# A graph attention and routed experts kernel on one core: attention and gate in one list of bodies, the experts in the same block

## The chip, the cores and the metric

The kernel runs on one core of a Trainium2 chip. A core has five engines that run side by side and meet at semaphores: TensorE (PE in the profile, its weight loads PEld), VectorE (DVE), ScalarE (ACT), GpSimd (POOL) and SyncE (SP), which here issues DMAs. The metric is the device time of one execution in microseconds, as a median of runs. The profiled execution has times of its own; all rows below are from it.

## What is computed

`x` has 32 graphs of 256 nodes with 128 features. A layer of graph attention with 4 heads is added to it, then a layer of experts in which each row (token) goes to one of 8.

```python
# x: (32, 256, 128), adj: (256, 256)
def gnn(x, adj, W, a):                      # W (4, 128, 32), a (4, 64)
    Wh = einsum('bnf,hfd->bhnd', x, W)
    ei, ej = einsum('bhnd,hd->bhn', Wh, a[:, :32]), einsum('bhnd,hd->bhn', Wh, a[:, 32:])
    e = ei[:, :, :, None] + ej[:, :, None, :]
    e = where(e > 0, e, 0.2 * e)
    att = softmax(where(adj > 0, e, -9e15), axis=-1)
    h = einsum('bhij,bhjd->bhid', att, Wh)  # heads side by side: 128 features
    return elu(h)
def ffn(x, W1, b1, Wg, bg, Wd, bd):         # W1 (128, 512), Wg (512, 8), Wd (8, 512, 128)
    H = gelu(x @ W1 + b1)
    probs = softmax(H @ Wg + bg)
    e = argmax(probs)                       # of each row
    return probs[e] * (H @ Wd[e] + bd[e])
x = x + gnn(layernorm(x), adj, W, a)
x = x + ffn(layernorm(x), W1, b1, Wg, bg, Wd, bd)
```

## The kernel before

The 8192 rows are 64 tiles of 128 rows. Four tiles, so two graphs, are a group: 16 groups for attention and gate. The routed rows make 72 tiles, 18 groups, for the experts.

*Attention*, per group: `stats_of` takes mean and variance (DVE), `rstd_of` raises the variance to the power -1/2 for a whole batch of groups (POOL, lines 396 to 407, batches by `BATCHES`, line 62), `normalise` writes `xn` (POOL), `transposes`, `project` and four `ei_head` run on PE, with `xT_out` on ACT. `e_out` copies `eh` (DVE), then a short chain goes to and fro between PE and DVE: `guard_rows`, `guard_max` (the row `gmax`), `guard_back`, `guard_args` (the rows `shifted` and `held`). `exps` and `steep_head` are ACT's, `V_out` and `C_head` (the rows `C`, the masked comparison of a head) DVE's, `V_high` ACT's and `V_low` (`Vlo`) POOL's. `sum_tiles` on PE makes the sums of two tiles, `divide` and `invert` on DVE the quotient's parts, `h_out` (`hh`) on POOL, `relu_h` (`hr`) on DVE, `exp_h` on ACT, `x_plus_relu` (`xr`) on POOL and `add_elu` on DVE, which writes `x_all` back and so ends the group.

*Gate*, per group: `stats_of2` (DVE), `rstd_of2` (POOL, the rows `p_veps` and `x_all`), `normalise2` (DVE), `transposes2` (PE), `high_part` (ACT), `low_part` (DVE), `hidden_chunks` (PE), `gelu` (ACT), `gate` (PE), `logits_out` (ACT), `logits_back` (PE), `choose`, `one_hot`, `sum_up` (DVE), `tanh` (ACT), `rank` (PE), `places` (DVE), and `put` (POOL): four indirect DMAs that store the rows in the lists of their experts in DRAM.

*Tables*: when all groups are counted, DVE works out where each list ends and which rows each expert tile takes (`start_i`, `expert_i`), and SP and ACT store filler rows (`fill`).

*Experts*, per group: SP loads the rows of four tiles (`xg`), DVE normalises, PE transposes and multiplies with W1 and the expert's Wd, ACT and DVE prepare the factors, and POOL scatters the rows to the output.

What sets the order is `run_stages` (line 76). Each engine has lists of pairs (lag, body) for each phase. In step t it runs through the list and calls each body for group t - lag. Between two phases the last steps of the first alternate with the first of the second. So the order within a list and the lags fix, on each engine, which work stands in front of which; between engines there are semaphores. The gate's step u thus stands behind step 17 + u of the attention. `START1` and `START2` say from which step ACT and PE run in a hardware loop; DVE and POOL are written out in full. Before its step's bodies, DVE has made the statistics of eight groups; `(-AHEAD, stats_of)` makes those of group t + 8.

The experts are in a second block (`with nc.Block()`): the first ends with a join of all engines, in front of which POOL waits for all puts to have landed and SP and ACT for all fillers.

## Time and profile before

| what | us |
|---|---|
| median of 3 runs | 489.18 (488.69 to 490.19) |
| the profiled execution, whole | 489.1 |
| its span | 487.4 |
| PE busy / PEld busy | 370.0 / 237.6 |
| DVE busy | 364.6 |
| ACT busy | 282.2 |
| POOL busy | 281.5 |

The span is what the trace covers, from the first to the last instruction; the whole execution has some time around it. Busy times overlap, so no sum of them gives the span. A row of a timeline gives the start, the length, the engine, the line, the operation with its output and inputs, a count where rows were merged, and in brackets how long the engine sat idle before it and what released it. Two matmuls in flight overlap in the rows, so for PE the distance of two starts says more than a length. A row of the windows gives the stretch, its length, the busy time and in brackets the number of instructions of PE, PEld, DVE, ACT and POOL in turn, then the granted TensorE clock as a share of the full one, the busy share of the DMA engines and what they moved.

### The profile page before, as it was taken

The numbers are of one execution on the slowest core, as the hardware profiler recorded it, in microseconds if no ns is written. First come the engines' busy times: TensorE is split into PE (matmuls) and PEld (weight loads), VectorE is DVE, ScalarE is ACT, GpSimd is POOL, SyncE is SP. The second block draws the span as 40 slices with busy tenths as digits, with TensorE's granted clock in tenths as the row PEclk, the third lists the DMA queues.
The fourth block names the chain that finished last, engine by engine and source line by source line (L and its number), as shares of the span: only waits on it lengthen the run. The fifth ranks groups of instructions, "written<-read, shape, count | busy, mean of one in ns | idle before, by whom it ended". The sixth has DMA issues, their size and how long they took to land. (4 is left out here: it accounts for less than half of the span.)

```text
span 487.4 us, 11876 instructions
## 1 busy us (share of the span) xinstructions
PE 370.0 (76%) x3469; PEld 237.6 (49%) x3470; DVE 364.6 (75%) x1236; ACT 282.2 (58%) x571; POOL 281.5 (58%) x337
## 2 busy tenths in 40 slices
PE   1578778997899984678888888501899999999970
PEld 0236556654666654334443444300566666766660
DVE  4778789987999996678888888642677777778740
ACT  1166668875867780486566665100777677677720
POOL 5333885778667654336878876740055455564553
PEclk9999989999999997599999999555999999999985
DMA  7920000000000000000111111122123222222210
GB/s 201 301 82 2 3 1 1 3 1 0 1 1 0 0 2 1 0 1 29 41 45 44 41 39 40 44 83 47 34 68 79 73 66 81 64 73 74 62 38 0
DMA packets 27723, 21.52 MB, mean 44 GB/s; under 512 B 5520, under 2 KB 24469, under 8 KB 27684
## 3 DMA queue, kind: packets, MB, share of 16 engines
q1 hardware_dynamic: 21536, 12.09, 9.9%
q0 software_dynamic: 4352, 8.53, 5.2%
q10 hardware_dynamic: 1796, 0.43, 0.4%
q8 instruction: 18, 0.29, 0.3%
q14 instruction: 21, 0.17, 0.1%
HBM read 11.91 MB, written 9.65 MB: 44 GB/s over the span
## 5 line engine op out<-in xcount | busy, mean ns | idle before, releaser
L1114 POOL DMA_INDIRECT out<-yo,idx_out x72 | 70.8, 983 | 84.8 <-DVE yo L1241 68.3
L551 ACT ACTIVATE steep<-psum,eh 128x256 bf16<-128x256 f32 x192 | 73.2, 481 | 30.2 <-PE psum L663 20.6
L481 POOL DMA_INDIRECT lists<-x_all,place x64 | 65.5, 1024 | 22.2 <-issue 22.2
L663 PE MATMUL psum<-xTs,Wa1rep 128*128 128x512 f32 x128 | 72.9, 652 | 2.6 <-DVE C L854 2.4
L1136 ACT ACTIVATE psum<-psum,b_sb 128x512 f32<-128x512 f32 x72 | 46.5, 662 | 30.2 <-PE psum L1169 30.1
L1191 PE MATMUL psum<-Wd_lo,H_hi 128*128 x288 | 60.0, 225 | 2.1 <-DVE H_lo L1228 2.0
L429 POOL TENSOR_TENSOR Vlo<-V,Vhi 128x528 f16<-128x528 f32 x32 | 37.9, 1186 | 38.0 <-ACT Vhi L528 38.0
L1193 PE MATMUL psum<-Wd_hi,H_lo 128*128 x288 | 59.4, 222 | 0.0
L1192 PE MATMUL psum<-Wd_hi,H_hi 128*128 x288 | 59.3, 221 | 0.0
L1228 DVE TENSOR_TENSOR H_lo<-psum,H_hi 128x512 f16<-128x512 f32 x72 | 47.8, 685 | 14.4 <-ACT H_hi L1143 14.3
L569 ACT ACTIVATE H<-psum,b_sb 128x512 f32<-128x512 f32 x64 | 42.0, 687 | 19.9 <-PE psum L718 19.7
L1143 ACT ACTIVATE H_hi<-psum 128x512 f16<-128x512 f32 x72 | 41.0, 600 | 0.6
L684 PE MATMUL psum<-Vhi,C 128*128 128x66 f16 x512 | 41.2, 197 | 0.0
L684 PE MATMUL psum<-Vlo,C 128*128 128x66 f16 x512 | 41.2, 197 | 0.0
L1217 DVE TENSOR_SCALAR xn<-xg 128x128 f32<-128x128 f32 x72 | 23.8, 376 | 18.7 <-DMA xg<-lists 18.6
L684 PEld LDWEIGHTS psum<-Vhi,C 128*128 128x128 bf16 x512 | 37.0, 100 | 0.0
L680 PE MATMUL psum<-Vhi,negmask 128*128 128x132 f16 x128 | 22.9, 230 | 18.3 <-issue 9.4
L684 PEld LDWEIGHTS psum<-Vlo,C 128*128 128x128 bf16 x512 | 35.0, 100 | 0.0
L1169 PE MATMUL psum<-p_xT_lo,W_hi 128*128 128x512 f16 x72 | 28.1, 390 | 8.8 <-DVE p_xT_lo L1223 3.2
L437 POOL TENSOR_TENSOR xr<-x_all,hr 128x512 f32<-128x512 f32 x16 | 21.2, 1328 | 22.7 <-issue 21.4
L716 PE MATMUL psum<-xT_lo,W_hi 128*128 128x512 f16 x64 | 25.3, 396 | 10.7 <-DVE xT_lo L939 10.7
L1192 PEld LDWEIGHTS psum<-Wd_hi,H_hi 128*128 128x128 f16 x288 | 28.4, 99 | 10.1
(157 smaller groups left out, 999.6 us busy)
## 6 DMA issues: line engine op xcount, KB each, us to landing
xg<-lists SPq DMA_DIRECT2D x72, 66.0 KB, 1.9
x_all<-in_x SPq DMA_DIRECT2D x16, 256.0 KB, 5.5
out<-yo,idx_out POOLq DMA_INDIRECT x72, 2.3
lists<-x_all,place POOLq DMA_INDIRECT x64, 2.4
lists<-nobody SPq DMA_DIRECT2D x5, 66.0 KB, 2.8
lists<-nobody ACTq DMA_DIRECT2D x4, 66.0 KB, 2.2
adj_i<-in_adj SPq DMA_DIRECT2D x1, 256.0 KB, 5.9
W_sb<-in_L_ffn_W SPq DMA_DIRECT2D x1, 256.0 KB
```

Source lines behind the costliest of these rows:

```text
L481: pool.indirect_dma_start(out=lists[:, :], out_offset=bass.IndirectOffsetOnAxis(ap=place[G.p][:, q:q + 1], axis=0), in_=x_all[:, G.n * Q + ...
L551: last = act.activation(steep[h % 2][:, b, jt, :], ei_ps[h][:, b * N:(b + 1) * N], ACT.Relu, bias=eh[G.p][:, 2, JT * b + jt, h:h + 1], sca ...
L569: act.activation(H_sb[G.p][:, k, :], h_ps[k][:], ACT.Gelu, bias=b1_sb[:, k:k + 1], scale=1.0 / W_SCALE).then_inc(s2_gelu, 1)
L663: pe.matmul(ei_ps[h][:], Wa1rep[:, h, :], xTs[G.p][:], start=True, stop=True).then_inc(s_ei[h], 1)
L684: last = pe.matmul(dst[:, h, :, :].rearrange("p t d -> p (t d)"), C[G.p][:, h, b, jt, i_cols], v[:, JT * b + jt, h, :, :].rearrange("p t d ...
L1114: pool.indirect_dma_start(out=out[:, :], out_offset=bass.IndirectOffsetOnAxis(ap=idx_out[G.p][:, q:q + 1], axis=0), in_=yo[G.p][:, q, :], ...
L1136: act.activation(h_ps[k][:], h_ps[k][:], ACT.Gelu, bias=b1_sb[:, k:k + 1], scale=1.0 / W_SCALE).then_inc(s4_gelu, 1)
L1143: act.activation(H_hi[G.p][:, k, :], h_ps[k][:], ACT.Copy).then_inc(s4_Hhi, 1)
L1191: pe.matmul(y, H_hi[G.p][tile], W_low, start=(k == 0), stop=False)
L1192: pe.matmul(y, H_hi[G.p][tile], W_high, start=False, stop=False)
L1193: pe.matmul(y, H_lo[G.p][tile], W_high, start=False, stop=False)
L1228: dve.tensor_tensor(H_lo[G.p][:, k, :], h_ps[k][:], H_hi[G.p][:, k, :], ALU.subtract).then_inc(s4_Hlo, 1)
```

## The change

`run_stages` with its phases becomes `run_steps`, with one list per engine that holds attention and gate together; the gate's lags are written as `SEAM + n` with `SEAM = 17`. All bodies stay, but they stand in another order and, in part, in other steps.

- On DVE, `C_head(0)` now opens the step, followed by `relu_h` and `V_out`; `C_head(1)`, of the group before, stands behind `V_out`. `invert` closes the step, one step sooner than before. `stats_of2` stands at SEAM - 4, four steps sooner than before, `normalise2` two steps sooner, `choose` and `places` one, `low_part` where it was. The split of W1 is made in step 5, and that of Wd in steps 29 to 32.
- The statistics: groups 1 to 4 are made ahead of the steps, 5 and 6 in step 0, then 7 and 8, 9 and 10, and from there one per step, at the end of a step.
- On POOL, `normalise` runs two steps sooner, the batches are (1, 5), (5, 9), (9, 11), (11, 13) and (13, 16) and follow behind `normalise` of groups 0, 2, 5, 7 and 9; `h_out` and the parts of `V_low` run one or two steps sooner; `rstd_of2` two steps sooner, behind `x_plus_relu`, and `put` one step later.
- On PE, `guard_back` follows `guard_rows` with nothing of the attention between; `ei_head(3)` and `ei_head(1)` stand between `transposes` and the first `sum_tiles`.
- On ACT, the bodies of a group run up to one step sooner; `gelu` is cut in two, chunks 2 and 3 first. Its semaphores and those of the hidden chunks are now one per chunk.
- In the gate PE and ACT no longer run in a loop, but are written out.
- The experts follow in the same block. SP waits for the fillers, the puts and the tables (`s3_tables`), PE for the tables, and the others for data alone. The buffers of the experts have other names where they would clash; their lists of bodies are the same.

```diff
-START1 = 8
-AHEAD = 8
+LOOP1 = (8, 16)
+SEAM = GROUPS + 1
+AHEAD = ((0,), (1, 2, 3, 4), (5, 6), (7, 8), (9, 10), (11,), (12,), (13,), (14,), (15,))
-BATCHES = ((0, 1), (1, 4), (4, 8), (8, 12), (12, 16))
+BATCHES = ((0, 1), (1, 5), (5, 9), (9, 11), (11, 13), (13, 16))
+BATCH_AFTER = (None, 0, 2, 5, 7, 9)
...
+def run_steps(eng, groups, buffers, start, end, stages):
+    def whole(t):
+        for lag, body in stages:
+            n = t - lag
+            if 0 <= n < groups:
+                body(Group(n, n // buffers, n % buffers))
...
+                sp.wait_ge(s3_fill, 16 * E)
+                for i in range(2):
+                    sp.wait_ge(s2_put[i], 16 * Q * GROUPS // 2)
+                sp.wait_ge(s3_tables, 2)
...
-                    for batch, (first, _) in enumerate(BATCHES):
-                        if G.n == (first if first < AHEAD else first - 3):
-                            rstd_of(batch)
+                    if G.n == 0:
+                        rstd_of(0)
...
+                    if G.n in BATCH_AFTER:
+                        rstd_of(BATCH_AFTER.index(G.n))
...
-                run_stages(pool,
-                           Phase(GROUPS, 2, GROUPS, [
-                    (1, normalise), (5, h_out), (3, V_low(1)), (5, x_plus_relu), (2, V_low(0))]),
-                           Phase(GROUPS, 2, GROUPS, [(5, put), (0, rstd_of2)]))
-                for i in range(2):
-                    pool.wait_ge(s2_put[i], 16 * Q * GROUPS // 2)
+                run_steps(pool, GROUPS, 2, 0, 0, [
+                    (SEAM + 6, put), (-1, normalise), (2, V_low(1)), (5, x_plus_relu), (SEAM - 2, rstd_of2),
+                    (3, h_out), (1, V_low(0))])
...
-                run_stages(act,
-                           Phase(GROUPS, 2, START1, [
-                    (2, steep_head(0)), (3, steep_head(1)), (2, exps), (5, exp_h), (2, steep_head(2)), (1, xT_out),
-                    (2, V_high), (1, split_weights)]),
-                           Phase(GROUPS, 2, START2, [
-                    (4, logits_out), (2, gelu), (1, high_part), (4, tanh)]))
+                run_steps(act, GROUPS, 2, *LOOP1, [
+                    (1, xT_out), (2, steep_head(2)), (SEAM + 1, high_part), (SEAM + 2, gelu((2, 3))), (2, V_high),
+                    (SEAM + 2, gelu((0, 1))), (1, steep_head(0)), (4, exp_h), (2, steep_head(1)), (SEAM + 3, tanh),
+                    (SEAM + 2, logits_out), (1, exps), (1, split_weights)])
...
-                run_stages(pe,
-                           Phase(GROUPS, 2, START1, [
-                    (1, transposes), (3, sum_tiles((0, 1))), (2, ei_head(1)), (1, project), (1, ei_head(0)),
-                    (3, sum_tiles((2, 3))), (1, guard_rows), (1, ei_head(3)), (1, guard_back), (1, ei_head(2))]),
-                           Phase(GROUPS, 2, START2, [
-                    (2, hidden_chunks((0, 1))), (4, logits_back), (2, hidden_chunks((2, 3))),
-                    (1, transposes2), (4, rank), (3, gate)]))
+                run_steps(pe, GROUPS, 2, *LOOP1, [
+                    (2, guard_rows), (SEAM + 3, hidden_chunks((2, 3))), (2, guard_back), (SEAM + 3, hidden_chunks((0, 1))),
+                    (SEAM + 4, logits_back), (2, ei_head(2)), (1, transposes), (2, ei_head(3)), (2, ei_head(1)),
+                    (SEAM + 1, transposes2), (SEAM + 3, gate), (3, sum_tiles((0, 1))), (SEAM + 4, rank), (1, project),
+                    (1, ei_head(0)), (3, sum_tiles((2, 3)))])
...
-                run_stages(dve,
-                           Phase(GROUPS, 2, GROUPS, [
-                    (-AHEAD, stats_of), (3, C_head(1)), (5, relu_h), (2, V_out), (6, add_elu), (2, C_head(2)),
-                    (3, divide(0)), (1, e_out), (4, invert), (2, C_head(3)), (1, guard_max), (3, divide(1)),
-                    (1, guard_args), (1, C_head(0))]),
-                           Phase(GROUPS, 2, GROUPS, [
-                    (0, split_W1), (5, places), (1, normalise2), (4, choose), (4, one_hot), (0, stats_of2), (1, low_part),
-                    (4, sum_up), (4, split_weights)]))
+                run_steps(dve, GROUPS, 2, 0, 0, [
+                    (2, C_head(0)), (5, relu_h), (2, V_out), (3, C_head(1)), (SEAM + 4, places), (6, add_elu),
+                    (2, C_head(2)), (SEAM, split_weights), (3, divide(0)), (1, e_out), (SEAM + 1, low_part),
+                    (SEAM + 4, sum_up), (2, C_head(3)), (SEAM - 4, stats_of2), (SEAM + 3, choose), (1, guard_max),
+                    (3, divide(1)), (1, guard_args), (0, stats_ahead), (SEAM + 3, one_hot), (SEAM - 1, normalise2),
+                    (3, invert), (5, split_W1)])
```

DVE in a step of the attention, before, from the end of the exponent chain on (`C` is written for head 0, head 1 and then head 2):

```order
L838 TENSOR_TENSOR shifted<-eh,psum 128x16 [waits guard_on_all_partitions]
L840 TENSOR_TENSOR shifted<-eh,psum 128x16
L843 TENSOR_SCALAR held<-shifted 128x16 [waits e_shifted]
L860 TENSOR_TENSOR C<-steep,mask 128x1024 [waits steep_of_head0,sums_of_tiles]
L860 TENSOR_TENSOR C<-steep,mask 128x1024 [waits steep_of_head1,sums_of_tiles]
L895 TENSOR_SCALAR hr<-hh 128x512 [waits h_ready]
L870 TENSOR_TENSOR V<-psum,V 128x16x32 [waits exps_ready]
L870 TENSOR_TENSOR V<-psum,V 128x16x32
L901 SCALAR_TENSOR_TENSOR x_all<-eh_exp,xr 128x4x128 [waits exp_h_ready,x_plus_relu]
L860 TENSOR_TENSOR C<-steep,mask 128x1024 [waits steep_of_head2,sums_of_tiles]
```

The same place in the changed kernel; the line numbers are its own:

```order
L979 TENSOR_TENSOR shifted<-eh,psum 128x16 [waits guard_on_all_partitions]
L981 TENSOR_TENSOR shifted<-eh,psum 128x16
L984 TENSOR_SCALAR held<-shifted 128x16 [waits e_shifted]
L1032 RECIPROCAL rden<-num 128x16 [waits numerators_of_tiles]
L1001 TENSOR_TENSOR C<-steep,mask 128x1024 [waits steep_of_head0,sums_of_tiles]
L1036 TENSOR_SCALAR hr<-hh 128x512 [waits h_ready]
L1011 TENSOR_TENSOR V<-psum,V 128x16x32 [waits exps_ready]
L1011 TENSOR_TENSOR V<-psum,V 128x16x32
L1001 TENSOR_TENSOR C<-steep,mask 128x1024 [waits steep_of_head1,sums_of_tiles]
L1042 SCALAR_TENSOR_TENSOR x_all<-eh_exp,xr 128x4x128 [waits exp_h_ready,x_plus_relu]
L1001 TENSOR_TENSOR C<-steep,mask 128x1024 [waits steep_of_head2,sums_of_tiles]
```

Two `C` stood together ahead of `hr` and `V`; now the reciprocal and one `C` stand ahead of them, and the other `C` behind.

POOL where it prepares groups 12 to 15 at once, before:

```order
L429 TENSOR_TENSOR Vlo<-V,Vhi 128x528 [waits sums_of_tiles,V_ready,V_high_part]
L401 TENSOR_SCALAR veps<-mv 128x16 [waits mean_var_ready]
L402 TENSOR_TENSOR mneg<-mv,minus 128x16
L404 TENSOR_TENSOR rstd<-veps,mhalf 128x16 [waits var_eps]
L407 TENSOR_TENSOR shift<-mneg,rstd 128x16 [waits mean_negated,rstd_ready]
L417 TENSOR_SCALAR xn<-x_all,rstd,shift 128x128 [waits normalising_shift,transposed]
L417 TENSOR_SCALAR xn<-x_all,rstd,shift 128x128 x3
L445 TENSOR_TENSOR hh<-num,rden 128x512 [waits relu_h_ready,exp_h_ready,denominator_inverted]
L429 TENSOR_TENSOR Vlo<-V,Vhi 128x528 [waits V_high_part,V_ready]
L437 TENSOR_TENSOR xr<-x_all,hr 128x512 [waits x2_ready,relu_h_ready]
```

POOL where it prepares groups 13 to 15, afterwards:

```order
L453 TENSOR_SCALAR xn<-x_all,rstd,shift 128x128 [waits normalising_shift,transposed]
L453 TENSOR_SCALAR xn<-x_all,rstd,shift 128x128 x3
L438 TENSOR_SCALAR veps<-mv 128x12 [waits mean_var_ready]
L439 TENSOR_TENSOR mneg<-mv,minus 128x12
L441 TENSOR_TENSOR rstd<-veps,mhalf 128x12 [waits var_eps]
L444 TENSOR_TENSOR shift<-mneg,rstd 128x12 [waits mean_negated,rstd_ready]
L467 TENSOR_TENSOR Vlo<-V,Vhi 128x528 [waits V_high_part,V_ready]
L475 TENSOR_TENSOR xr<-x_all,hr 128x512 [waits x2_ready,relu_h_ready]
L483 TENSOR_TENSOR hh<-num,rden 128x512 [waits relu_h_ready,exp_h_ready,denominator_inverted]
L467 TENSOR_TENSOR Vlo<-V,Vhi 128x528 [waits sums_of_tiles,V_ready,V_high_part]
L453 TENSOR_SCALAR xn<-x_all,rstd,shift 128x128 [waits normalising_shift,transposed]
```

The four rows of the batch stood ahead of `xn` and `hh`; now they stand behind `xn`, and are of 12 tiles.

POOL in the last steps of the attention, where the gate's first statistics are raised to their power (`p_veps` and `x_all`), before:

```order
L429 TENSOR_TENSOR Vlo<-V,Vhi 128x528 [waits sums_of_tiles,V_ready,V_high_part]
L472 TENSOR_SCALAR p_veps<-x_all 128x4 [waits p2_mean_var_ready]
L474 TENSOR_TENSOR x_all<-p_veps,mhalf 128x4 [waits p2_var_eps]
L445 TENSOR_TENSOR hh<-num,rden 128x512 [waits relu_h_ready,exp_h_ready,denominator_inverted]
L429 TENSOR_TENSOR Vlo<-V,Vhi 128x528 [waits V_high_part,V_ready]
L437 TENSOR_TENSOR xr<-x_all,hr 128x512 [waits x2_ready,relu_h_ready]
L472 TENSOR_SCALAR p_veps<-x_all 128x4 [waits p2_mean_var_ready]
L474 TENSOR_TENSOR x_all<-p_veps,mhalf 128x4 [waits p2_var_eps]
```

And in the changed kernel:

```order
L475 TENSOR_TENSOR xr<-x_all,hr 128x512 [waits x2_ready,relu_h_ready]
L510 TENSOR_SCALAR p_veps<-x_all 128x4 [waits p2_mean_var_ready]
L512 TENSOR_TENSOR x_all<-p_veps,mhalf 128x4 [waits p2_var_eps]
L483 TENSOR_TENSOR hh<-num,rden 128x512 [waits relu_h_ready,exp_h_ready,denominator_inverted]
L467 TENSOR_TENSOR Vlo<-V,Vhi 128x528 [waits sums_of_tiles,V_ready,V_high_part]
L467 TENSOR_TENSOR Vlo<-V,Vhi 128x528 [waits V_high_part,V_ready]
L475 TENSOR_TENSOR xr<-x_all,hr 128x512 [waits x2_ready,relu_h_ready]
L510 TENSOR_SCALAR p_veps<-x_all 128x4 [waits p2_mean_var_ready]
```

The pair of the gate stood between `Vlo` and `hh`; now it stands behind `xr` and ahead of the next group's `hh`, with `Vlo` of both heads behind that.

## Rows read from the trace of the kernel before

**Rows 1.** Windows: a:b, length, then as told in the section above

```profile
24.70:177.40 152.70, 132.78 (x1466) 89.71 (x1467) 133.04 (x365) 110.51 (x272) 101.32 (x123) 0.99 0.03 7
54.40:79.20 24.80, 19.39 (x207) 13.32 (x207) 20.81 (x59) 16.51 (x39) 21.61 (x26) 0.93 0.00 1
177.40:221.90 44.50, 28.10 (x254) 16.66 (x254) 32.89 (x112) 22.62 (x41) 17.92 (x19) 0.81 0.00 1
222.80:324.30 101.50, 74.55 (x498) 38.27 (x496) 81.86 (x411) 51.68 (x91) 79.79 (x86) 0.91 0.15 48
324.30:332.90 8.60, 0.00 (x0) 0.00 (x0) 0.00 (x0) 0.00 (x0) 0.00 (x0) 0.50 0.03 10
332.90:487.40 154.50, 124.83 (x1224) 87.19 (x1224) 100.63 (x252) 93.23 (x162) 70.78 (x72) 0.92 0.22 60
```

**Rows 2.** Timelines, DVE then PE, at the start: start, length, what, [idle before]

```profile
20.38 0.84 DVE L781 BATCH_NORM_STATS2 stats<-x_all 128x6 f32<-128x128 f32 x4
...
21.55 0.18 DVE L822 COPY eh<-psum 128x48 f32<-128x48 f32 x1
...
24.69 0.17 DVE L838 TENSOR_TENSOR shifted<-eh,psum 128x16 f32<-128x16 f32 x1 [2.02 <-PE psum L644]
...
22.15 1.98 PE L663 MATMUL psum<-xTs,Wa1rep 128*128 128x512 f32 x2
```

**Rows 3.** Timeline of DVE, the row `shifted` of three steps

```profile
108.35 0.17 DVE L838 TENSOR_TENSOR shifted<-eh,psum 128x16 f32<-128x16 f32 x1 [0.23 <-PE psum L644]
...
121.01 0.17 DVE L838 TENSOR_TENSOR shifted<-eh,psum 128x16 f32<-128x16 f32 x1 [0.59 <-PE psum L644]
...
177.39 0.17 DVE L838 TENSOR_TENSOR shifted<-eh,psum 128x16 f32<-128x16 f32 x1 [0.37 <-PE psum L644]
```

**Rows 4.** Timelines, POOL then DVE, of the slow step from 108.35

```profile
105.46 2.93 POOL L404 TENSOR_TENSOR rstd<-veps,mhalf 128x16 f32<-128x16 f32 x1
...
108.68 2.77 POOL L417 TENSOR_SCALAR xn<-x_all,rstd,shift 128x128 f32<-128x128 f32 x4
...
108.64 1.29 DVE L860 TENSOR_TENSOR C<-steep,mask 128x1024 bf16<-128x1024 bf16 x2
112.50 1.40 DVE L895 TENSOR_SCALAR hr<-hh 128x512 f32<-128x512 f32 x1 [2.57 <-POOL hh L445]
```

**Rows 5.** Timeline of DVE in a usual step of the attention

```profile
130.97 1.28 DVE L860 TENSOR_TENSOR C<-steep,mask 128x1024 bf16<-128x1024 bf16 x2
132.18 0.41 DVE L895 TENSOR_SCALAR hr<-hh 128x512 f32<-128x512 f32 x1
...
133.71 0.87 DVE L901 SCALAR_TENSOR_TENSOR x_all<-eh_exp,xr 128x512 f32<-128x512 f32 x1
...
138.51 0.28 DVE L831 TENSOR_REDUCE gmax<-psum 8x1 f32<-8x128 f32 x1 [0.27 <-PE psum L639]
...
139.84 0.17 DVE L838 TENSOR_TENSOR shifted<-eh,psum 128x16 f32<-128x16 f32 x1 [0.24 <-PE psum L644]
```

**Rows 6.** Timeline of PE in the same step; the first is a sum_tiles' first

```profile
132.56 0.22 PE L680 MATMUL psum<-Vhi,negmask 128*128 128x132 f16 x1 [0.68 <-issue]
...
134.01 1.10 PE L663 MATMUL psum<-xTs,Wa1rep 128*128 128x512 f32 x2
134.95 1.12 PE L632 MATMUL psum<-Wcat,xTs 128*128 128x140 f32 x8
```

**Rows 7.** Timeline of POOL where attention ends, its first rstd_of2

```profile
187.97 0.47 POOL L472 TENSOR_SCALAR p_veps<-x_all 128x4 f32<-128x4 f32 x1 [5.00 <-DVE x_all L923]
```

**Rows 8.** Timeline of POOL in the gate: one group's puts and the rstd_of2

```profile
275.32 1.16 POOL L481 DMA_INDIRECT lists<-x_all,place  x1 [0.19 <-issue]
...
280.30 0.25 POOL L472 TENSOR_SCALAR p_veps<-x_all 128x4 f32<-128x4 f32 x1
...
281.87 1.16 POOL L481 DMA_INDIRECT lists<-x_all,place  x1 [0.19 <-issue]
```

**Rows 9.** The page, DMA issues: operation, count, median us to landing

```profile
lists<-x_all,place POOLq DMA_INDIRECT x64, 2.4
```

More of the change, by code:

```diff
@@ L301, in build @@
         s2_lo = sem("p2_low_part")
[L302 to L303 removed]
+        s2_h = [sem(f"p2_hidden_chunk{k}") for k in range(KC)]
+        s2_gelu = [sem(f"p2_gelu_chunk{k}") for k in range(KC)]
         s2_gate = sem("p2_gate_logits")
@@ L380, in _, with load @@
                 fill(sp, range(0, E, 2))
+                sp.wait_ge(s3_fill, 16 * E)
+                for i in range(2):
+                    sp.wait_ge(s2_put[i], 16 * Q * GROUPS // 2)
+                sp.wait_ge(s3_tables, 2)
+                def load(G):
+                    starts = values_of(sp, start_i, G, E * LIST)
+                    for q in range(Q):
+                        if from_group(G, 3):
+                            sp.wait_ge(s4_yo, Q * (G.n - 3) + q + 1)
+                        sp.dma_start(xg[G.p][:, q, :], lists[bass.ds(starts[q], P), :]).then_inc(s4_in[G.p][q], 16)
+                run_steps(sp, SGROUPS, NB4, *LOOP4, [(0, load)])
             @block.gpsimd
@@ L705, in body @@
                     def body(G):
-                        if not from_group(G, 1):
+                        if not from_group(G, 1) and chunks == (2, 3):
                             pe.wait_ge(s_V, 2 * GROUPS)
@@ L724, in gate @@
                         pe.wait_ge(s_num, Q // 2 * GROUPS)
-                    pe.wait_ge(s2_gelu, KC * (G.n + 1))
+                    for k in range(KC):
+                        pe.wait_ge(s2_gelu[k], G.n + 1)
                     if from_group(G, 1):
@@ L773, in _, with transposes, hidden, body @@
                           ).then_inc(s2_total, 1)
+                def transposes(G):
+                    pe.wait_ge(s4_xn, G.n + 1)
+                    if from_group(G, 1):
+                        pe.wait_ge(s4_lo, G.n)
+                    for q in range(Q):
+                        last = pe.transpose(xT_ps[:, q * P:(q + 1) * P], xn4[G.p][:, q, :], ident[:])
+                    last.then_inc(s4_xT, 1)
+                def hidden(k, part):
+                    W_part, x_part = ((W1_hi, xT_lo4), (W1_lo, xT_hi4), (W1_hi, xT_hi4))[part]
+                    def body(G):
+                        if k == 0 and part == 0:
+                            pe.wait_ge(s4_lo, G.n + 1)
+                        if part == 0 and from_group(G, 1):
+                            pe.wait_ge(s4_Hlo, KC * (G.n - 1) + k + 1)
+                        last = pe.matmul(h_ps[k][:], W_part[:, k * P:(k + 1) * P], x_part[G.p][:],
+                                         start=(part == 0), stop=(part == 2))
+                        if part == 2:
+                            last.then_inc(s4_h, 1)
+                    return body
@@ new lines, in two_tiles @@
+                def two_tiles(q0, k_hidden):
+                    work = [(3, expert(q0 + n // KC, n % KC)) for n in range(2 * KC)]
+                    for part, n in ((2, 6), (1, 3), (0, 0)):
+                        work.insert(n, (2, hidden(k_hidden, part)))
+                    return work
+                first = [(2, hidden(k, part)) for k in range(2) for part in range(3)]
+                pe.wait_ge(s3_tables, 2)
+                run_steps(pe, SGROUPS, NB4, *LOOP4,
+                          first + [(3, load_experts)] + two_tiles(0, 2) + [(1, transposes)] + two_tiles(2, 3))
```

301 lines of the change are left out of this document (124 added, 177 removed).

## The prediction

> **What bounds the kernel now.** I read the profile in four passes: the windows, to see which stretch costs what; then the DVE timeline of the attention; then POOL's timeline of the gate; and last the stretch in which nothing runs. All numbers are of the profiled execution: its span is 487.4 us, its time 489.1 us, so 1.7 us lie around the span, and the median of the runs is 489.18 us. I sum against 489.1 and take the two as one.
>
> The span falls into parts, cut at three landmarks: the DVE row `shifted`, the last link of a group's exponent chain, once per group; the end of `places` of group 0; and the first and the last put, the four scattered stores of a group's rows. From the start to the first `shifted` it is 24.7 us, the fifteen steps to the last one 152.7, the seam from there to the end of the first `places` 44.5, the puts 101.5, an empty stretch 8.6, and the experts 154.5 [rows 1]; 0.9 us lie between the seam and the first put.
>
> In the attention no engine is full, and yet a step is near its floor: DVE has idle gaps of 0.27 and 0.24 us [rows 5], PE one of 0.68 [rows 6]. From 121.01 to 177.39 there are six steps, 9.40 us each; the step from 108.35 to 121.01 takes 12.66 [rows 3], and the two between 54.40 and 79.20 together 24.8 [rows 1]. In those three POOL raises 16 tiles' variances to a power (2.93 us) ahead of `xn` and of `hh`, and DVE stands 2.57 us before `hr`, which needs `hh` [rows 4]. In the gate POOL is the bound: a group's puts take 4.98 us (275.32 to 280.30), its rstd_of2 the rest of 6.55 (to 281.87), with no gap over 0.3 us [rows 8]. In the stretch of 8.6 us no engine is busy [rows 1].
>
> **Start.** Ahead of the first `eh` DVE now does the statistics of nine groups, afterwards of six. One takes 1.17 us (20.38 to 21.55), and `eh` follows at once [rows 2], so it comes 3.5 us earlier. Behind it PE runs an ei_head of 1.98 us at half clock between guard_rows and guard_back, and DVE waits 2.02 us for that chain [rows 2]; afterwards guard_back follows guard_rows directly. I take 1.1 us of the wait (bounds 0 and 2.0). The first `shifted` comes 4.6 us earlier: at 20.1.
>
> **Fifteen steps of attention.** *POOL's batches* move behind `xn`, which itself runs two steps earlier, and are smaller after the second. Each of the three slow steps has 3.25 us over the usual 9.41 [rows 3]; all of that, 9.6 us, goes. The cover is POOL's idle time: 101.3 of 152.7 us are busy [rows 1]. If it were gone, one batch would cost its 2.93 again [rows 4].
>
> *The order in a step* gets longer. The loop that closes a step now is: `C` of heads 0 and 1 on DVE, sum_tiles on PE, ei_head, project, ei_head, sum_tiles, guard_rows, then `gmax` and the exponent chain on DVE, and `C` again. Afterwards `C` of head 1 stands behind `hr` and `V`, and sum_tiles has to wait for it. `hr` and `V` take 1.53 us (132.18 to 133.71) [rows 5], invert ahead of them some 0.15 (nearest row: `shifted`, as small an operation, 0.17; bounds 0.1 and 0.4), and they enter the loop; an ei_head of 0.94 us (134.01 to 134.95) [rows 6] leaves it, since it now stands ahead of sum_tiles; and the wait of 0.24 us for guard_back [rows 5] falls into the longer path. 9.41 + 1.53 + 0.15 - 0.94 - 0.24 = 9.9 us, for fifteen steps 148.5. The bounds are 9.0 (DVE without its two gaps) and 10.9 (a wait of 1.0 for POOL in each step, rival B).
>
> *Statistics.* Nine groups' now stand in these steps, between the exponent chain and `C` of head 0, in the loop: 9 x 1.17 = 10.5 us; from this go 3.4, since the first three steps lack `hr` (3 x 0.33) and the first both sum_tiles (2 x 1.45, 132.56 to 134.01 [rows 6]), 3.9 together, of which PE's half clock at the start takes back some 0.5 (an ei_head of the start takes 1.98, later 0.94). The first four of the gate's statistics now stand behind head 3 in the last steps; each is as large (1.2), with some 0.3 of it in the wait for guard_rows: 3.5. Splitting W1 moves into a step of the attention: about 1.0, two DVE operations on 512 columns like `hr` and `C` (0.41, 0.65) [rows 5]. For waits of the two engines for each other (rival B) I put 1.4 (bounds 0 and 15). Sum: 148.5 + 10.5 - 3.4 + 3.5 + 1.0 + 1.4 = 161.5 us, against 152.7. So the attention gives back what the batches bring, and the last `shifted` stands at 181.6 instead of 177.4.
>
> **The seam.** Here I expect the most. DVE is busy for 32.9 of the 44.5 us [rows 1]. The rest is a knot: POOL's first rstd_of2 waits 5.00 us for statistics that DVE does late, and `hh` and `Vlo` of the last groups are queued behind it [rows 7]; DVE in turn waits for these. Afterwards the statistics are four steps ahead, rstd_of2 stands behind x_plus_relu and finds them done, and `places` of group 0 comes one step of the list sooner. What is late next is the gate's own chain of one group (transposes, hidden, gelu, gate, rank), with two table loads of ACT for exp and gelu as now. I take DVE's work as what is left, less one group's statistics (1.2) and plus 0.3 of waits: 32 us. Bounds: 28 and 40.
>
> **Puts.** The puts remain, 16 x 4.98 = 79.7 us. Of the sixteen rstd_of2 eleven now stand behind the first put, afterwards eight, so three of 1.57 us (6.55 less 4.98) [rows 8] go: 4.7. Eleven would make 79.7 + 17.3 = 97.0; the 101.5 hold 4.5 of hiccups, of which I leave 2.4. So 79.7 + 12.6 + 2.4 = 94.7 us. This needs the gate to deliver a group every 4.98 us at the end; the cover is that statistics and normalising are then over. If DVE and PE can't, hiccups grow by a few tenths per group; bounds 93 and 101.
>
> **The join.** Between the last put and the first load of the experts lie 8.6 us. Landing of a put takes 2.4 us from its issue [rows 9], some 1.5 after its end. SP then reads four registers and issues. In place of the join of five engines and a branch SP waits for the puts, the fills and the tables. For registers and issue I take 2.5 (bounds 1.5 and 5.5), so 4.0 in all. Behind SP's wait only these loads are queued. The Trainium skill says (Runtime: NRT & Kernel Launch, Instruction fetch mechanics) that a taken branch outside the current window stops an engine until code is fetched; no row here divides the 8.6 us, so whether a fetch was in them stays open.
>
> **Sum.** 20.1 + 161.5 + 32 + 0.9 + 94.7 + 4.0 + 154.5 + 1.7 = 469.4 us, 19.7 less. The experts' bodies keep their order.
>
> **Rivals.** *A, the step does not grow* (15%): PE fills its gap of 0.68 [rows 6] otherwise than I have it, and the step closes at 9.3. Then 461.
>
> *B, POOL and DVE collide in each step* (15%). `hr` takes 0.41 us where POOL idles, and 1.40 where it starts right behind `hh`, when POOL has gone on to its next instruction [rows 4, 5]. So POOL can hold DVE up, by some 1.0 us, one instruction. Now POOL is idle under `C` and `hr`; afterwards invert releases `hh` right before them, and `Vlo`, `xr` and `xn` stand elsewhere. If `hr` waits a full instruction of 1.0 us in each step, 469.4 + 15 = 484. Against it: `C` starts first, and the pair of `C` of rows 4 was not parted by POOL. The rule of the Trainium skill (GPSIMD Engine Reference, Key points) that GpSimd shares SBUF interfaces with VectorE, to the cost of instructions in a two-port mode or with two SBUF inputs, speaks for this rival; by that rule `hr`, `C` and `held` would all be open to it, and with one such wait a step the sum would be 484.
>
> *C, the seam keeps its length* (8%): the gate's chain for one group fills the 44.5 us. Then 482.
>
> *D, slower* (7%): the collisions of B come twice per step, once before `hr` and once before `C` of head 0, where `xr` or `Vlo` is still at work. This lies in the loop, 2.1 us a step, 31 us in all: 501. From 1.3 us a step on (19.7 / 15) the change loses.
>
> *E, the join stays* (5%): waiting in place costs what the join costs; 474. The change would then not do there what it says.
>
> **How the numbers follow.** My forecast has 50%: 469.4. Faster than 487.7 are forecast, A, B, C, E: 0.93 less a share for errors that add up, 0.90. Slower than 490.6: 0.07; between, 0.03 (0.3% is about what a measurement of this kernel tells from no change). The range takes in A, B, C and E: 455 to 485; low is A (461) with the good bounds of the seam (28 for 32) and of the puts (93 for 94.7), high is B.
>
> **What would show it.** Right: fifteen steps between the first and last `shifted` of some 161 us, usual ones of 9.9, none of 12; the first `shifted` at 20; 32 us to the first `places`; POOL gapless from there, 95 us; 4 us to the first load. Wrong: `hr` rows of 1.4 us in most steps (B, D), POOL waiting between puts for `places`, or a DVE that waits for ACT behind table loads in the seam.

## The result and the profile after

| | before | after |
|---|---|---|
| median, us | 489.16 (4 runs, 488.69 to 490.19) | 483.94 (4 runs, 481.74 to 487.61) |
| ratio of the two | | 0.990, 95% interval 0.987 to 0.992 |
| profiled execution, us | 489.1 | 487.6 |
| its span, us | 487.4 | 485.8 |

The change brings 5.2 us where 19.7 were forecast. The runs of the changed kernel also scatter more than those of before (5.9 us from the lowest to the highest, against 1.5), and the profiled one is the longest of its four, so the sum below is of an execution 3.7 us above the median.

The windows of the changed kernel at the same landmarks as in [rows 1] (stretch, length, busy us and instructions of PE, PEld, DVE, ACT, POOL, PEclk, DMA):

```profile
19.70:197.50 177.80, 139.12 (x1466) 97.67 (x1467) 148.73 (x423) 111.49 (x274) 109.92 (x135) 0.94 0.05 14
53.60:107.80 54.20, 40.77 (x413) 29.78 (x412) 43.19 (x122) 33.15 (x78) 31.86 (x41) 0.87 0.01 1
121.00:152.30 31.30, 25.88 (x310) 18.08 (x309) 27.48 (x67) 21.35 (x55) 20.86 (x24) 1.00 0.00 1
197.50:233.90 36.40, 25.31 (x240) 16.37 (x239) 30.40 (x103) 18.87 (x35) 20.33 (x21) 0.81 0.00 1
235.00:328.90 93.90, 72.90 (x516) 38.99 (x514) 76.26 (x389) 52.59 (x96) 74.71 (x80) 0.91 0.16 52
328.90:331.90 3.00, 0.00 (x0) 0.00 (x0) 0.00 (x0) 0.00 (x0) 0.00 (x0) 0.50 0.07 23
331.90:485.80 153.90, 125.34 (x1224) 86.77 (x1224) 100.38 (x252) 93.20 (x162) 70.77 (x72) 0.93 0.23 60
```

| stretch | before | forecast | after |
|---|---|---|---|
| start to the first `shifted` | 24.7 | 20.1 | 19.7 |
| fifteen steps of attention | 152.7 | 161.5 | 177.8 |
| seam, to the first `places` | 44.5 | 32 | 36.4 |
| to the first put | 0.9 | 0.9 | 1.0 |
| puts | 101.5 | 94.7 | 94.0 |
| to the first load of the experts | 8.6 | 4.0 | 3.0 |
| experts | 154.5 | 154.5 | 153.9 |
| around the span | 1.7 | 1.7 | 1.8 |
| sum | 489.1 | 469.4 | 487.6 |

Six of the eight terms are within 1.0 us. The loss is in the attention, 16.3 us, and in the seam, 4.4. The windows show that the loss in the attention isn't spread evenly: from 53.6 to 107.8 there are four steps of 13.2 to 13.7 us at a clock of 0.87, from 121.0 to 152.3 three of 10.45 at 1.00. All steps in order are 10.6, 13.0, 10.2, 13.7, 13.7, 13.6, 13.2, 13.1, then three of 10.45 and four of 11.2 to 11.4.

First a usual step, the timelines of DVE and POOL:

```profile
131.38 0.16 DVE L979 TENSOR_TENSOR shifted<-eh,psum 128x16 f32<-128x16 f32 x1
...
132.36 1.27 DVE L1036 TENSOR_SCALAR hr<-hh 128x512 f32<-128x512 f32 x1
133.55 1.27 DVE L1011 TENSOR_TENSOR V<-psum,V 128x512 f32<-128x512 f32 x2
134.75 0.67 DVE L1001 TENSOR_TENSOR C<-steep,mask 128x1024 bf16<-128x1024 bf16 x1
...
141.83 0.16 DVE L979 TENSOR_TENSOR shifted<-eh,psum 128x16 f32<-128x16 f32 x1
...
131.98 1.36 POOL L483 TENSOR_TENSOR hh<-num,rden 128x512 f32<-128x512 f32 x1 [0.66 <-DVE rden L1032]
```

Next to [rows 5]: the step takes 10.45 us instead of 9.41; `hr` takes 1.27 us instead of 0.41. It starts 0.4 us after `hh` on POOL, of another group and another buffer, and ends 0.3 us behind it. `V`, which has no `hh` beside it by then, takes its 0.6 each, and `C` of head 1 ends at 135.42; sum_tiles starts at 135.73.

Then PE in a slow step and in a usual one: the starts of its two sum_tiles, the windows between these, and the starts in the usual step:

```profile
73.58 0.27 PE L756 MATMUL psum<-Vhi,negmask 128*128 128x132 f16 x1 [3.33 <-issue]
...
78.28 0.22 PE L756 MATMUL psum<-Vhi,negmask 128*128 128x132 f16 x1
...
73.50:78.30 4.80, 4.72 (x51) 4.19 (x52) 2.69 (x7) 0.50 (x1) 4.13 (x8) 0.68 0.00 0
135.70:139.10 3.40, 3.37 (x51) 2.83 (x52) 2.45 (x7) 0.32 (x1) 2.91 (x5) 1.00 0.01 2
...
135.73 0.22 PE L756 MATMUL psum<-Vhi,negmask 128*128 128x132 f16 x1 [1.43 <-issue]
...
139.07 0.22 PE L756 MATMUL psum<-Vhi,negmask 128*128 128x132 f16 x1
```

In the slow step PE stands 3.33 us before the first sum_tiles, since DVE comes to `C` of head 1 later by the statistics and the split of W1; the first matmul behind it is at 0.27 us instead of 0.22, and from one sum_tiles' start to the other's it takes 4.70 us (73.58 to 78.28) instead of 3.34. The window behind that wait has a mean granted clock of 0.68 of the full one, so part of it is at the lower level, 1.2 GHz; the usual one, with a wait of 1.43 us, is at 2.4 GHz throughout.

### The profile page after: what moved, and what is told of

Its sections match the earlier page's. It is cut to its first block and busy times, and to the rows that moved or that the text cites. A ratio compares the mean times of both kernels' runs of the same rounds, so it can differ in the third digit from the quotient of the medians.

```text
span 485.8 us, 11812 instructions
## 1 busy us (share of the span) xinstructions
PE 370.8 (76%) x3469; PEld 244.7 (50%) x3470; DVE 368.9 (76%) x1236; ACT 280.6 (58%) x571; POOL 286.4 (59%) x341
## 3 DMA queue, kind: packets, MB, share of 16 engines
q1 hardware_dynamic: 21536, 12.09, 10.1%
## 5 line engine op out<-in xcount | busy, mean ns | idle before, releaser
L599 ACT ACTIVATE steep<-psum,eh 128x256 bf16<-128x256 f32 x192 | 75.4, 488 | 64.5 <-PE psum L739 54.3
L467 POOL TENSOR_TENSOR Vlo<-V,Vhi 128x528 f16<-128x528 f32 x32 | 41.4, 1296 | 46.0 <-ACT Vhi L576 46.0
L739 PE MATMUL psum<-xTs,Wa1rep 128*128 128x512 f32 x128 | 67.7, 634 | 0.2 <-ACT steep L599 0.2
L760 PE MATMUL psum<-Vhi,C 128*128 128x66 f16 x512 | 46.3, 207 | 0.0
L760 PE MATMUL psum<-Vlo,C 128*128 128x66 f16 x512 | 46.1, 206 | 0.0
L760 PEld LDWEIGHTS psum<-Vhi,C 128*128 128x128 bf16 x512 | 41.6, 107 | 0.0
L483 POOL TENSOR_TENSOR hh<-num,rden 128x512 f32<-128x512 f32 x16 | 21.2, 1322 | 33.7 <-DVE rden L1032 33.7
L760 PEld LDWEIGHTS psum<-Vlo,C 128*128 128x128 bf16 x512 | 39.9, 107 | 0.0
L756 PEld LDWEIGHTS psum<-Vhi,negmask 128*128 128x128 bf16 x128 | 13.2, 105 | 50.6 <-issue 49.4
L1001 DVE TENSOR_TENSOR C<-steep,mask 128x1024 bf16<-128x1024 bf16 x48 | 33.6, 703 | 0.7 <-ACT steep L599 0.7
L1210 DVE TENSOR_SCALAR xn<-xg 128x128 f32<-128x128 f32 x72 | 23.1, 374 | 13.4 <-DMA xg<-lists 13.1
```

Source lines behind the costliest of these rows:

```text
L599: last = act.activation(steep[h % 2][:, b, jt, :], ei_ps[h][:, b * N:(b + 1) * N], ACT.Relu, bias=eh[G.p][:, 2, JT * b + jt, h:h + 1], sca ...
L739: pe.matmul(ei_ps[h][:], Wa1rep[:, h, :], xTs[G.p][:], start=True, stop=True).then_inc(s_ei[h], 1)
L760: last = pe.matmul(dst[:, h, :, :].rearrange("p t d -> p (t d)"), C[G.p][:, h, b, jt, i_cols], v[:, JT * b + jt, h, :, :].rearrange("p t d ...
```

## Experiments

All are the changed kernel with the edit shown, unless it says otherwise; times are medians, each beside the kernel before on the same chip.

**1. The statistics under DVE's wait**

```diff
-(1, guard_args), (0, stats_ahead), (SEAM + 3, one_hot)
+(1, guard_args), (SEAM + 3, one_hot)
-(2, C_head(2)), (SEAM, split_weights)
+(2, C_head(2)), (0, stats_ahead), (SEAM, split_weights)
```

> The statistics ahead move from the end of a DVE step to behind C of head 2, where DVE stands 0.75 us (usual steps) to 1.8 us (slow ones) before the quotient's first row. Theory 1 (the statistics in the loop stretch PE's idle time before the first sum_tiles from 1.4 to 2.4 us, and the granted clock then falls to half, which makes both sum_tiles 1.4 us longer together): the steps of 13 to 13.7 us between 30 and 121 us fall to about 10.7, fifteen steps from 177.8 to some 163, the whole to about 470. Rival (the clock is low there for another reason, only the 1.2 us of DVE's work move under a wait): steps of 12.3, whole about 478. Rival (POOL's collisions make these steps long): no change within 1 us of 484.

Measured: 473.67 us, ratio 0.968 (0.965 to 0.970). From 53 to 107 us the clock is full:

```profile
53.00:107.00 54.00, 41.77 (x509) 28.83 (x508) 50.32 (x130) 38.13 (x90) 39.71 (x49) 1.00 0.01 2
```

From sum_tiles to sum_tiles it is 3.34 us in every step but that of POOL's last batch. Of the steps only four are over 10.7 before the gate's statistics begin: 11.3, 12.2 and 11.6 us, where W1 is split and batches run, and the first. Fifteen steps take 161.6 us instead of 177.8 (163 were expected); the first `shifted` comes 2.5 us later, since a step's statistics now stand ahead of its `eh`. The whole lies between the 470 of theory 1 and the 478 of its rival; the clock decides for theory 1, and the rival with collisions alone falls. One point is not as expected: in two steps PE still waited 2.22 and 2.33 us, and the clock stayed up; the length of one wait isn't the whole of it.

**2. PE kept at work before sum_tiles**

```diff
+for _ in range((0, 2 if isinstance(G.n, int) and G.n < 6 else 1)[h == 1]):
+    pe.matmul(ei_ps[h][:], Wa1rep[:, h, :], xTs[G.p][:], start=True, stop=True)
 pe.matmul(ei_ps[h][:], Wa1rep[:, h, :], xTs[G.p][:], start=True, stop=True
           ).then_inc(s_ei[h], 1)
```

> PE repeats ei_head(1) into the same bank, twice up to group 5 and once from then on, right ahead of the first sum_tiles, so that its idle time there is filled with work of no use (0.94 us each); DVE is unchanged. Theory 1: the idle time ahead of sum_tiles falls from 2.4 to 0.6 us, the granted clock stays full, and the two sum_tiles take 3.4 us from start to start in the slow steps instead of 4.8; six or seven steps lose 1.3 us each, whole about 476; usual steps stay at 10.45. Rival (the clock there does not hang on PE's idle time): 4.8 us stay, whole 484 or above.

Measured: 476.68 us, ratio 0.974 (0.971 to 0.976), though PE does more. The window of the first four of the five steps that were slow:

```profile
53.20:101.40 48.20, 41.02 (x427) 26.62 (x426) 42.48 (x122) 33.08 (x78) 30.07 (x38) 1.00 0.01 2
```

The five steps take 59.2 us (53.2 to 112.4) where the changed kernel takes 67.3 (53.6 to 120.9), and DVE's list wasn't touched. The half clock alone is worth 8.2 us in the fifteen steps (169.6 instead of 177.8) and 7.3 in the medians. The Trainium skill ("TensorE: Matmul & The Clock Gate", HAM oscillation) tells of a kernel in which a wait for data ahead of each burst of matmuls lowers the clock in every round. Here a wait did so in six of the fifteen steps, and the usual steps, with 1.43 us of it, kept the full clock.

**3. `hh` released behind `hr`**

```diff
-(2, C_head(0)), (5, relu_h), (2, V_out)
+(2, C_head(0)), (5, relu_h), (4, invert), (2, V_out)
-(3, invert), (5, split_W1)
+(5, split_W1)
```

> DVE's reciprocal, which releases hh on POOL, stands behind hr instead of ahead of C of head 0; hh then starts when hr is over. Theory 2 (hr, 1.27 us instead of 0.41, is held until hh's end, since both are at work on SBUF): hr takes 0.41 in every step. If V, which reads PSUM, is not held by hh, a usual step falls from 10.45 to about 9.6 and the whole by 10 to 12 us, to 473; if V is held as well, V takes 2.1 instead of 1.28 and the whole stays at 484. Rival (hr is long for its place in the list, not for hh): hr stays at 1.27.

Measured: 468.89 us, ratio 0.957 (0.954 to 0.959), more than either branch of the expectation. DVE, then POOL, in a usual step:

```profile
130.35 0.42 DVE L1036 TENSOR_SCALAR hr<-hh 128x512 f32<-128x512 f32 x1
130.68 0.25 DVE L1032 RECIPROCAL rden<-num 128x16 f32<-128x16 f32 x1
130.98 1.29 DVE L1011 TENSOR_TENSOR V<-psum,V 128x512 f32<-128x512 f32 x2
...
131.01 1.05 POOL L483 TENSOR_TENSOR hh<-num,rden 128x512 f32<-128x512 f32 x1 [1.47 <-DVE rden L1032]
```

`hr` is at 0.42 us in all steps, `hh` is 1.05 instead of 1.36, and the two `V` under it take 0.6 each as ever. A usual step is 9.80 us. The five slow steps become 11.3, 13.0, 11.3, 10.8 and 11.4: with `hr` short, PE's wait is 0.8 to 1.8 us in four of them and the clock stays up. In the one of 13.0 it is 2.61 us, and the window behind it is at 0.68.

**4. `C` of head 1 in its old place**

```diff
-(2, C_head(0)), (5, relu_h), (2, V_out), (3, C_head(1))
+(2, C_head(0)), (3, C_head(1)), (5, relu_h), (2, V_out)
```

> C of head 1 stands right behind C of head 0 again, ahead of hr and V, as in the kernel before; all else as in the changed kernel. Theory 3 (hr and V in the loop between the exponent chain and the first sum_tiles are what lengthens a usual step): the first sum_tiles starts 2.4 us sooner in a step, PE's idle time ahead of it shrinks from 1.4 to near 0, so the clock stays full in the slow steps too; the step is then held by DVE's own work at about 9.4, slow steps at 10.6, fifteen steps about 150, whole about 457. Rival (DVE's work alone sets the step): usual steps stay near 10.4, whole within 3 us of 484.

Measured: 464.49 us, ratio 0.947 (0.945 to 0.950). Better by 19 us, but not at the 457 of theory 3, and usual steps of 10.2 instead of 9.4:

```profile
126.64 3.13 DVE L1001 TENSOR_TENSOR C<-steep,mask 128x1024 bf16<-128x1024 bf16 x2
129.69 0.41 DVE L1036 TENSOR_SCALAR hr<-hh 128x512 f32<-128x512 f32 x1
...
126.48 1.28 POOL L475 TENSOR_TENSOR xr<-x_all,hr 128x512 f32<-128x512 f32 x1
127.71 1.51 POOL L483 TENSOR_TENSOR hh<-num,rden 128x512 f32<-128x512 f32 x1
```

The pair of `C` takes 3.13 us where it took 1.28 in [rows 5]: the first waits for `xr` to end, the second for `hh`. The hold went with `hh` to whatever stands behind the reciprocal.

**5 and 6. Both moves, and all three**

The lists of 1 and 3 together; then `C` of head 1 ahead of `hr` as well.

> The changed kernel with the statistics ahead under DVE's wait for the quotient (as in e1) and the reciprocal behind hr (as in e3); C of head 1 stays behind V. Theory 1 and 2 hold apart from each other: e1 gave 10.3 us of 484, e3 15.1; of the latter some 4 are in steps that e1 shortens too, so 21 together, whole about 462, usual steps 9.8. Rival (the two gains are the same gain, PE's clock): whole about 468.

> As e5, and C of head 1 right behind C of head 0. In e4 hh, released just ahead of the two C, held the second of them (a pair of C took 2.1 to 3.1 us instead of 1.3); here hh starts behind hr, under V, which in e3 was not held. Theory 2 and 3: the pair of C takes 1.3, hr 0.42, V 1.28, a usual step 9.1 to 9.3 with DVE as its bound, whole about 453. Rival (V is held once hh lies wholly under it): V above 2 us and steps of 10, whole about 462.

Measured: 465.29 us (0.952, 0.949 to 0.954) and 462.05 us (0.945, 0.943 to 0.947). Experiment 5 lies halfway between its theory (462) and its rival (468). It brings only 3.6 us over 3, where the same move alone brought 10.3: two thirds of that gain 3 had won already, for the most part PE's clock; and the first `shifted` comes 2.4 us later, since a step's statistics now stand ahead of its `eh`. In 6 the pair of `C` is at 1.28 and `V` isn't held, but usual steps are at 9.5, not 9.1 to 9.3:

```profile
115.32 0.93 DVE L984 TENSOR_SCALAR held<-shifted 128x16 f32<-128x16 f32 x1
116.16 1.28 DVE L1001 TENSOR_TENSOR C<-steep,mask 128x1024 bf16<-128x1024 bf16 x2
...
114.94 1.27 POOL L475 TENSOR_TENSOR xr<-x_all,hr 128x512 f32<-128x512 f32 x1
```

`held` waits for `xr`. The rival's time, 462, came, but not by its mechanism, since `V` isn't held: the whole was 9 us off the 453 of the theory.

**7. Two blocks again**

The experts' bodies of all engines in a second `with nc.Block()`; SP's waits stay in the first.

> The changed kernel, but the experts' bodies of all five engines stand in a second block with a join of engines between, as in the kernel before; SP's waits stay in the first. If the join and the branch are the whole of what fell there (8.6 us before, 3.0 us in the changed kernel from the end of the last put to the first load), the stretch is 8 to 9 us and the whole 5.5 us longer, about 489.5. Rival (what fell was POOL's wait for the landing, which now overlaps SP's own): 3 to 5 us, whole 484 to 486.

Measured: 487.49 us (10 runs, ratio 0.995, 0.992 to 0.998), 3.6 us over the changed kernel.

```profile
324.29 0.95 POOL L509 DMA_INDIRECT lists<-x_all,place  x1 [0.31 <-issue]
...
332.31 0.95 SPq L1103 DMA_DIRECT2D xg<-lists  x2
```

From the end of the last put (325.24) to the first load it is 7.1 us, against 3.0 with one block and 8.6 before. So the join and the branch cost 4.1 us, and neither branch of the expectation (8 to 9 us, or 3 to 5) was met. That the other 1.5 fell with the way in which the puts are waited for is argued, and not shown. The lists of attention and gate are those of the changed kernel, and yet their stretches are shorter in this profiled execution: fifteen steps take 176.6 us instead of 177.8, since the clock fell in five of them instead of six, and the seam is this:

```profile
195.98:230.20 34.22, 21.91 (x243) 13.91 (x241) 30.34 (x103) 19.20 (x35) 20.34 (x21) 0.95 0.01 1
```

That is 34.2 us at a clock of 0.95, where the profiled execution of the changed kernel has 36.4 at 0.81. So at least a part of the changed kernel's scatter is the clock's.

**8. The gate's statistics two steps later**

```diff
-(SEAM - 4, stats_of2)
+(SEAM - 2, stats_of2)
```

> The gate's statistics two steps later than in the changed kernel (SEAM - 2 instead of SEAM - 4), so that POOL's rstd_of2 waits for them again with hh and Vlo queued behind. As the prediction had it, this knot is what made the seam 44.5 us instead of 36.4: the seam grows by 5 to 8 us, less 1.8 us in the last two steps of the attention that lose 0.9 us each, whole about 488. Rival (the seam shrank for the order in the list and not for the statistics): the seam stays within 1.5 us of 36.4, whole about 483.

Measured: 529.32 us, ratio 1.082 (1.080 to 1.086). Neither was right: the seam is 34.2 us (193.9 to 228.1), as in experiment 7, though POOL's rstd_of2 waits up to 4.83 us for statistics in it. The first put comes only 10 us behind the seam, and from there the gate takes 10.8 us a group in most groups instead of 5 to 6.5. POOL, then DVE:

```profile
269.15 0.23 POOL L510 TENSOR_SCALAR p_veps<-x_all 128x4 f32<-128x4 f32 x1 [4.26 <-DVE x_all L1063]
...
270.70 1.22 POOL L519 DMA_INDIRECT lists<-x_all,place  x1 [0.19 <-issue]
...
266.31 0.17 DVE L1141 CAST place<-place_f 128x4 uint32<-128x4 f32 x1 [5.11 <-DMA lists<-x_all,place]
...
267.56 0.86 DVE L1058 BATCH_NORM_STATS2 p_stats<-x_all 128x6 f32<-128x128 f32 x4
```

DVE's `place` waits 5.11 us for puts to land, of the group two before, that reuses its buffer; the statistics stand behind it in DVE's list; POOL waits 4.26 us for the statistics in front of its next puts. Each waits for the other once per group. So the last two of the four steps of lead are what lets the puts run gapless, and they are not what shortens the seam.

**9. `xr` away from `held`**

```diff
-(SEAM + 6, put), (-1, normalise), (2, V_low(1)), (5, x_plus_relu), (SEAM - 2, rstd_of2),
-(3, h_out), (1, V_low(0))
+(3, h_out), (1, V_low(0)), (1, V_low(1)), (4, x_plus_relu), (SEAM - 3, rstd_of2),
+(SEAM + 5, put), (-2, normalise)
```

On top of experiment 6.

> As e6, and on POOL xr (x_plus_relu) and Vlo of head pair 1 stand behind Vlo of pair 0, ahead of xn, so that POOL is at xn and not at xr when DVE writes held. In e6 held took 0.9 us instead of 0.17 in each of the usual steps, until xr was over. Theory 2: held is back at 0.17, usual steps fall from 9.5 to 8.9, whole about 455. Rival (xn, an operation with scalars, holds DVE just as xr did, or waits itself until DVE is through): held stays at 0.9 or xn grows; whole 460 to 464.

Measured: 457.84 us, ratio 0.935 (0.933 to 0.937), the fastest of all here and 26 us below the changed kernel.

```profile
120.67 0.17 DVE L984 TENSOR_SCALAR held<-shifted 128x16 f32<-128x16 f32 x1
...
119.91 2.97 POOL L453 TENSOR_SCALAR xn<-x_all,rstd,shift 128x128 f32<-128x128 f32 x4
```

`held` is back at 0.17 us and usual steps are at 8.86, as expected; one of 10.17 stands among them, with `held` at 1.28. The rival had `xn` grow, and it did: 2.97 us for four rows instead of 1.73, under DVE's two `C`. The usual step doesn't wait for it.

**10 and 11. The batches alone**

In the kernel before, batches behind `xr`; in the changed kernel, batches ahead of `xn`.

> The kernel before, with one part of the change alone: POOL's batches stand behind xr, between other work of a step, instead of ahead of xn and hh; their sizes are as before. The prediction's term: the three slow steps lose 3.25 us each, 9.6 together, since POOL idles 1.7 and 1.3 us around xr: whole 479.5. Rival (a batch of 3.6 us is longer than the gaps, and delays Vlo, xn and hh by what is over): the slow steps lose 1.5 each, whole about 484.5. Second rival (DVE's operations are held while the power runs): no gain, 489.

> The changed kernel with its batches ahead of xn (of groups 1, 3, 6, 8, 10) instead of behind xn of the groups before (0, 2, 5, 7, 9); sizes as in the changed kernel. If POOL's idle time covers a batch wherever it stands in the new order, as the prediction assumes for its place: within 1.5 us of 484. Rival (ahead of xn and Vlo it delays xr and hh, as in the kernel before): two steps more of 13 instead of 10.5, whole about 488.

Measured: 486.47 us (0.994, 0.993 to 0.996) and 482.89 us (0.990, 0.985 to 0.994). In 10 the steps of 12.4 and 12.5 us become 10.1 and 10.3, but one of 10.3 becomes 12.2, and the last slow one only falls from 12.7 to 12.2: DVE again waits 0.94 and 2.06 us for `hh`. A batch of 16 tiles is 3.6 us, and POOL's gap there is 1.3, as the first rival had it. In 11 nothing is lost against the changed kernel: the medians differ by 1.0 us, less than either kernel scatters. Its single steps differ (one is 15.5 us long, others are shorter), so this says nothing finer than that the place in the new order makes no large difference.

**12. Both disturbances away**

The edit of experiment 3, and that of 2 with one repeat up to group 5.

> The changed kernel with both disturbances taken away and its order else as it is: the reciprocal behind hr (e3), and PE's ei_head(1) repeated once up to group 5, so that PE does not stand idle before sum_tiles (e2). Theories 1 and 2 add up: in e3 two or three steps still had a half clock (4.7 to 4.9 us from sum_tiles to sum_tiles instead of 3.34), 1.4 us each; they go, and fifteen steps take 158 us, against the prediction's 160.1 without its 1.4 for waits; whole about 465. Rival (the clock in e3 falls for PE's work before and not for its idle time): 161.8 us stay, whole 469 or above.

Measured: 465.96 us, ratio 0.953 (0.951 to 0.954).

```profile
19.40:180.20 160.80, 136.01 (x1478) 91.48 (x1479) 139.03 (x423) 110.61 (x274) 105.23 (x135) 0.98 0.06 17
```

Fifteen steps take 160.8 us, a usual one 9.80. By the profiled executions this is 17.0 us less than the changed kernel, and what each experiment brings in these steps doesn't add up to it: 2 alone brings 8.2, 1 alone 16.2 and 3 alone 16.0, since 1 and 3 both shorten PE's wait and so keep the clock.

## Why the prediction was wrong, step by step

- *Start*: 19.7 for 20.1. Right in size. The half clock that the prediction gives the ei_head of 1.98 us there isn't in the trace, whose granted clock is 1.00 in that stretch; why it takes twice as long as later stays open:

```profile
22.15:24.13 1.98, 1.98 (x4) 0.47 (x3) 0.28 (x1) 1.24 (x4) 0.00 (x0) 1.00 1.06 290
```

- *The order in a step*: the sum held, its cover did not. With the hold of `hr` taken away (12) a usual step is 9.80 and fifteen take 160.8, against 9.9 and 161.5 forecast. The changed kernel itself has 10.45. Terms of the 161.5 may have made up for each other. The prediction knew the hold, as rival B, with 1.0 us from [rows 4], and put 1.4 us for all fifteen steps. The step that failed is the reason given against it, that "`C` starts first": `C` does start first and isn't held, but it is over at 132.4, with `hh` at work since 131.98. The reciprocal releases `hh`, and `hr`, the second operation behind it, falls into it in eleven of the twelve steps that have an `hr`; in the other the split of W1 lies between. The row is 0.86 us longer each time, 9.5 in all; the step itself, in the seven where the clock is full in both kernels, is 0.65 to 0.87 longer than in 12, 0.73 in the mean, so about 8 in eleven. The kernel before shows such holds too: in its usual step `x_all` takes 0.87 us and not 0.68 [rows 5], and in the slow one `xn`, begun 0.04 us after the pair of `C`, takes 2.77 [rows 4] instead of the usual 1.74. So that pair stayed together because it came first, and POOL was held in its stead.
- *PE's clock*: missing in the sum. The prediction counted the 1.17 us of each group's statistics in the loop and the 1.53 of `hr` and `V`, but not that PE stands idle for both together, and that the clock then falls: 4.7 to 5.0 us from sum_tiles to sum_tiles instead of 3.34, in six steps (8.9 us by the trace, 8.2 by experiment 2). Both causes together, about 8 + 8.9 us less the 1.4 put for waits, are 15.5; missing were 16.3, and experiment 12 gives 17.0 back. In the kernel before, the three slow steps have 5.1 to 5.3 us from sum_tiles to sum_tiles where 4.2 are usual, but the clock fell in one of them alone; in the others PE waits once more, 0.69 us for `V` and 0.55 for ACT's `xTs`:

```profile
57.90:63.03 5.13, 4.44 (x54) 3.06 (x52) 4.56 (x8) 4.57 (x8) 3.63 (x4) 1.00 0.00 0
70.78:76.05 5.27, 5.27 (x53) 4.22 (x52) 5.12 (x10) 4.60 (x8) 3.78 (x5) 0.78 0.00 0
112.18:117.44 5.26, 4.63 (x54) 3.01 (x54) 4.87 (x9) 3.66 (x7) 3.58 (x4) 1.00 0.00 0
```

- *POOL's batches*: the prediction took it that all 9.6 us go (by [rows 1] and [rows 3] the three steps have 6.0 + 3.25 = 9.2 over the usual). In the kernel before, the place alone brings 2.7 (experiment 10). In the changed kernel they still cost some: a batch pushes `xr` behind the exponent chain, where it holds `held` (0.92 and 1.03 us) and once `C`, as these rows of POOL and DVE show:

```profile
104.35 2.31 POOL L441 TENSOR_TENSOR rstd<-veps,mhalf 128x12 f32<-128x12 f32 x1
...
108.05 1.29 POOL L475 TENSOR_TENSOR xr<-x_all,hr 128x512 f32<-128x512 f32 x1
...
108.28 1.61 DVE L1001 TENSOR_TENSOR C<-steep,mask 128x1024 bf16<-128x1024 bf16 x1
```

- *Seam*: 36.4 for 32. Rival C (44.5 stays) fell. The size was off by two things. One is PE's clock: the same lists take 34.2 at a clock of 0.95 instead of 0.81 (7). The other is the holds, which were not counted there either:

```profile
199.50 1.27 DVE L1036 TENSOR_SCALAR hr<-hh 128x512 f32<-128x512 f32 x1
...
211.58 1.53 DVE L1001 TENSOR_TENSOR C<-steep,mask 128x1024 bf16<-128x1024 bf16 x1
213.03 1.75 DVE L1042 SCALAR_TENSOR_TENSOR x_all<-eh_exp,xr 128x512 f32<-128x512 f32 x1
...
221.04 1.53 DVE L1042 SCALAR_TENSOR_TENSOR x_all<-eh_exp,xr 128x512 f32<-128x512 f32 x1
...
211.46 1.10 POOL L483 TENSOR_TENSOR hh<-num,rden 128x512 f32<-128x512 f32 x1 [2.96 <-DVE rden L1032]
212.52 1.71 POOL L475 TENSOR_TENSOR xr<-x_all,hr 128x512 f32<-128x512 f32 x1
...
221.99 1.72 POOL L475 TENSOR_TENSOR xr<-x_all,hr 128x512 f32<-128x512 f32 x1
```

`C`, `x_all` twice and `hr` take 1.53, 1.75, 1.53 and 1.27 us instead of 0.68, 0.68, 0.68 and 0.41: 3.6 us together. With `hr` free the seam is 33.6 (12) to 34.4 (3) at clocks of 0.80 and 0.81, and 32.5 at 0.95 (5). The cause was also not the one named, or not in full: with half the lead, and POOL waiting for statistics again, the seam is as short (8). Whether the place of rstd_of2 in POOL's list shortens it, or the two steps of lead that 8 keeps, no run here parts.
- *Puts*: 94.0 for 94.7, POOL gapless. Right, with eight rstd_of2 behind the first put as counted; and the cover that it names, work done ahead, is worth 45 us (8).
- *Join*: 3.0 for 4.0; the join itself is 4.1 of the 5.6 us (7). Rival E fell.
- *Rivals*: what came is B (484) in time, but that its number was met is luck: B had 1.0 us in all fifteen steps, and what ran has some 0.73 in eleven and 1.4 in six, by the clock, which B doesn't have. D, two holds in each step, came in experiment 4 instead, with 1.85 us a step.
